# An eight-core block of attention and feed-forward: TensorE's last jump waits for the last variances, the queries of groups 2 and 3 are made ahead of the loop, and some copies of ScalarE change their place

## The chip, the cores and the metric

The program runs on the 8 cores of one Trainium2 chip. Every core computes 256 of the 2048 rows (row 8i + core), with no exchange between cores. The time is the device time of the slowest core in microseconds. A profiled execution has a span, from the first to the last instruction of a core, and its own time, which is a little longer.

## The reference

```python
def _L0_attn_ref(x_bld, Wq, Wkv_down, Wk_up, Wv_up, Wout):      # 16 heads of 64, latents of 32
    q_blhd = jnp.einsum('bld,dhk->blhk', x_bld, Wq)
    latent_bll = jnp.einsum('bld,dc->blc', x_bld, Wkv_down)
    k_blhd = jnp.einsum('blc,chk->blhk', latent_bll, Wk_up)
    v_blhd = jnp.einsum('blc,chk->blhk', latent_bll, Wv_up)
    attn = jnp.einsum('bqhd,bkhd->bhqk', q_blhd, k_blhd) / 8     # causal mask, then softmax
    y_blhd = jnp.einsum('bhqk,bkhd->bqhd', attn, v_blhd)
    return jnp.einsum('bqhd,hdo->bqo', y_blhd, Wout)
def _L0_ffn_ref(hidden_states, W, b, lora_down, lora_up, down_aux, up_aux):
    lilora_weight = up_aux @ (lora_up @ (lora_down @ down_aux))
    return hidden_states @ W.T + b + hidden_states @ lilora_weight.T
x = x + _layernorm(_L0_attn_ref(_layernorm(x), ...))             # x is 1 x 2048 x 128, float32
x = x + _layernorm(_L0_ffn_ref(_layernorm(x), ...))
```

## The kernel before

**Start.** The rows, the keys (four chunks of 512 tokens, as x and as its transpose), the attention weights in two halves and late weights come in by DMA, all but two transfers issued by SP. TensorE runs matmuls on the identity while it waits: `WARM_UP = (9, 5, 4)` of them in three places. `join_queries(b)` (line 1013) multiplies Wq by Wk_up for half b of the heads, and ScalarE copies the result to `A` (line 480). `queries(step)` (line 999) gives the queries in latent space: step 0 is head group 0, step 1 group 1, step 2 groups 2 and 3 together. ScalarE and VectorE split them into a high and a low float16 part (`queries_hi`, line 485, and `queries_lo`, line 735). Group 0 is spread to the four partition quarters by TensorE. Groups 1 to 3 go by way of DRAM: SP writes `q_scratch` and reads it back as `qstack` in four transfers a group (`ship_queries`, lines 363 and 368).

**Keys.** For chunk c: `key_latents` (968) and `latents_by_token` (975) on TensorE; `key_stats` (713, 716) on VectorE; the inverse deviation on GpSimd (383, 385); `latents(c)` (723) on VectorE; `keys_hi` (471) on ScalarE; `keys_lo` (730) on VectorE; `stack_keys` (982) on TensorE; `keys_stacked` (475) on ScalarE. Units 0 to 2 need chunk 0, unit 3 and 4 chunk 1, units 5 and 6 chunk 2, units 7 and 8 chunk 3.

**The loop.** Four groups of four heads make nine units each, 36 in all; unit n takes one or two key tiles with 256 score columns a head. TensorE computes `scores` (836, 843), two or three units ahead; ScalarE the exponentials (424), 1.0 us for a whole unit; TensorE `values` (860, and 864 for the sums of the narrow tiles); VectorE adds the wide tiles to `acc` (588 to 593). A ring of 7 `probs` buffers lies between. At unit 4 of a group TensorE adds `acc` of the group before to its denominators (`denominators`, 871), and VectorE divides at unit 5 (`normalise`, 538 to 545). Each engine follows its own list, written out in `between(n)` and in the order of the calls; PSUM's eight banks are shared by hand, which is why some steps wait for others.

**The bound.** Gram products (1045, 1046), a chain of small products (801) and VectorE's `bound_of_rows` (552 to 566) show whether softmax may go without a maximum. `worst` is transposed by TensorE after unit `WORST_UNIT` = 15 (898), which waits for `y_norm` of group 0 since it uses that group's bank. `bound()` writes the flag, on which every engine branches after the loop; with these inputs the short branch is taken.

**The tail** (`pe_tail`, lines 939 to 957). The LoRA product goes through `t1` (940), `t2` (945), `w_sum` (942, 947) and `w_eff` (949), each copied by ScalarE; `project` (809) gives the attention's output; VectorE and ScalarE do the layer norms; two transfers write the rows. After the branch every engine jumps to the common end and sends a semaphore (the DRAIN of line 159); GpSimd releases all when each has come.

## Time and profile before

| | |
|---|---|
| time, 3 runs | 81.24, 81.49, 84.28 us; median 81.49 |
| the profiled execution | 81.34 us; span of its slowest core, number 7: 79.4 us |
| spans of the eight cores | 78.5, 76.1, 78.8, 75.6, 77.7, 77.7, 76.9, 79.4 us |
| busy on core 7 | TensorE 64.4 us (81%), VectorE 53.8 (68%), ScalarE 46.4 (58%) |
| chain that ended last | TensorE 48%, VectorE 17%, DMA 12%, ScalarE 10%, issue 6% |
| granted clock, mean | 0.919 on core 7 to 0.975 on core 6 |

The shares are means over a start that waits for DMA, a loop and a tail. Since the time is that of the slowest core, the eight spans have to be read one by one: the cores run the same program and differ by 3.8 us.

### The profile page before, as it was taken

What the parts mean: (1) busy time and instruction counts of PE and PEld (TensorE: products, weight loads), DVE (VectorE), ACT (ScalarE), POOL (GpSimd) and SP (SyncE); (2) the same over time, 40 slices, a digit from 0 to 9 for tenths busy, and PEclk for the clock granted to TensorE, in tenths of its full rate; (3) what the DMA queues carried; (4) which work ended last, traced back from release to release, by engine and by line L of the source; (5) the groups of instructions that cost most, each with busy time, mean ns of one, the idle gap of its engine ahead of it and who ended that gap; (6) DMA issues with size and microseconds to landing.
All of it is one profiled execution on the core that took longest, in us unless ns stands there. A gap on an engine that the chain in (4) does not pass through costs nothing.

```text
span 79.4 us, 3547 instructions; the slowest of 8 cores (75.6 to 79.4 us)
## 1 busy us (share of the span) xinstructions
PE 64.4 (81%) x1551; PEld 46.1 (58%) x1551; DVE 53.8 (68%) x174; ACT 46.4 (58%) x72; POOL 7.0 (9%) x23
## 2 busy tenths in 40 slices
PE   2976847999987959999999659999999999977000
PEld 2966644445635746657777328776876795844000
DVE  1005073489638279179999999999999973777910
ACT  1501104456797567299999339997899874034100
POOL 4001305006560000000000000000000000000000
PEclk9999995557999999999999999999999999999555
DMA  1999889996022000003233100000000000000020
GB/s 18 174 158 158 116 225 340 271 365 237 19 79 61 4 0 8 0 8 132 72 94 87 32 0 8 0 8 0 8 8 0 8 0 12 0 0 0 8 76 6
DMA packets 4307, 5.57 MB, mean 70 GB/s; under 512 B 448, under 2 KB 2880, under 8 KB 4288
## 3 DMA queue, kind: packets, MB, share of 16 engines
q1 hardware_dynamic: 4000, 4.64, 21.8%
q10 hardware_dynamic: 288, 0.66, 4.3%
q8 instruction: 14, 0.23, 1.1%
q14 instruction: 5, 0.04, 0.2%
HBM read 4.77 MB, written 0.52 MB: 67 GB/s over the span
## 4 chain that ended last, share of the span: by engine, by line
PE 48%; DVE 17%; DMA 12%; ACT 10%; issue 6%; DVEq 1%; SPq 0%; ACTq 0%
DMA xk<-x_keys 12%; PE PS L843 12%; PE PS L860 11%; ACT probs L424 5%; DVE acc L593 4%; PE PS L999 4%; PE PS L864 3%; PE PS L809 2%; PE PS L836 2%; PE PS L871 2%; PE PS L982 2%; PE PS L968 1%; PE PS L1013 1%; PE PS L793 1%; PE PS L989 1%
## 5 line engine op out<-in xcount | busy, mean ns | idle before, releaser
L424 ACT ACTIVATE probs<-PS 128x1024 f32<-128x1024 f32 (+1 forms) x36 | 33.4, 1002 | 4.2 <-PE PS L843 4.0
L593 DVE TENSOR_TENSOR acc<-acc,probs 128x320 f32<-128x320 f32 (+7 forms) x54 | 24.9, 529 | 0.2 <-DVE acc L588 0.2
L860 PE MATMUL PS<-probs,lat 128*32 128x256 f32 (+15 forms) x512 | 25.1, 280 | 0.0
L843 PE MATMUL PS<-qstack,kstack 128*32 128x512 f16 (+7 forms) x384 | 21.4, 318 | 0.0
L860 PEld LDWEIGHTS PS<-probs,lat 128*32 128x32 f32 x512 | 14.6, 110 | 4.2 <-issue 0.2
L864 PE MATMUL PS<-probs,ones 128*32 128x112 f32 (+8 forms) x240 | 10.0, 224 | 0.0
L843 PEld LDWEIGHTS PS<-qstack,kstack 128*32 128x32 f16 x384 | 8.4, 97 | 2.2
L836 PE MATMUL PS<-unseen,ident_b 128*32 128x128 bf16 (+1 forms) x144 | 8.7, 217 | 0.8 <-DMA qstack<-q_scratch 0.6
L995 PE MATMUL PS<-ident 128*128 128x128 f32 x36 | 6.5, 347 | 1.6 <-POOL ident L392 1.6
L995 PEld LDWEIGHTS PS<-ident 128*128 128x128 f32 x36 | 5.9, 255 | 1.7 <-POOL ident L392 1.6
L836 PEld LDWEIGHTS PS<-unseen,ident_b 128*32 128x32 bf16 x144 | 4.2, 96 | 4.6 <-DMA qstack<-q_scratch 0.9
L864 PEld LDWEIGHTS PS<-probs,ones 128*32 128x32 f32 x240 | 6.4, 111 | 0.0
L713 DVE BATCH_NORM_STATS2 k_stats<-xk 128x6 f32<-128x128 f32 x16 | 3.5, 279 | 2.8 <-DMA xk<-x_keys 2.8
L730 DVE TENSOR_TENSOR k_parts<-lat,k_parts 128x256 f16<-128x256 f32 x4 | 1.7, 425 | 4.5 <-ACT k_parts L471 4.5
L385 POOL TENSOR_TENSOR k_rstd<-k_rstd,pow_half 128x4 f32<-128x4 f32 x4 | 4.1, 1033 | 0.3
L591 DVE TENSOR_TENSOR acc<-probs 128x480 f32<-128x480 f32 x6 | 3.9, 651 | 0.0
L735 DVE SCALAR_TENSOR_TENSOR q_parts<-PS,q_parts 128x256 f16<-128x256 f32 (+1 forms) x3 | 1.5, 513 | 3.2 <-ACT q_parts L485 3.2
L743 DVE BATCH_NORM_STATS2 r_stats<-early_sb 128x6 f32<-128x128 f32 x2 | 0.6, 277 | 4.6 <-DMA early_sb<-early 4.6
L999 PE MATMUL PS<-xlnT,A 128*128 128x256 f32 x8 | 3.2, 536 | 0.3 <-ACT xlnT L496 0.3
L1013 PE MATMUL PS<-wqk_sb 128*128 128x64 f32 x16 | 2.2, 283 | 1.3 <-DMA wqk_sb<-wqk 1.3
L475 ACT COPY kstack<-PS 128x512 f16<-128x512 f16 x4 | 2.3, 586 | 1.3 <-PE PS L982 1.2
L982 PE MATMUL PS<-ident,k_parts 128*128 128x128 f16 x16 | 1.8, 243 | 1.6 <-DVE k_parts L730 1.6
(112 smaller groups left out, 68.4 us busy)
## 6 DMA issues: line engine op xcount, KB each, us to landing
xk<-x_keys SPq DMA_DIRECT2D x4, 256.0 KB, 9.1
late_sb<-late SPq DMA_DIRECT2D x1, 923.0 KB, 10.0
xT<-x_keysT SPq DMA_DIRECT2D x3, 256.0 KB, 10.0
qstack<-q_scratch SPq DMA_DIRECT2D x12, 64.0 KB, 2.2
wqk_sb<-wqk ACTq DMA_DIRECT2D x1, 384.0 KB, 9.8
wqk_sb<-wqk SPq DMA_DIRECT2D x1, 384.0 KB, 11.7
xT<-x_keysT ACTq DMA_DIRECT2D x1, 256.0 KB, 6.0
q_scratch<-q_parts SPq DMA_DIRECT2D x1, 256.0 KB, 2.5
```

What stands on the lines that cost most here:

```text
L385: nc.gpsimd.tensor_tensor(dst, dst, pow_half[:, 0:dst.shape[-1]], ALU.pow).then_inc(rstd_rdy, 1)
L424: nc.scalar.activation(probs[:, n % RING, :, 0:HALF * halves].rearrange("p h (b n) -> p b h n", n=HALF), slot(n)[:, 0:halves, :, :], ACT.E ...
L591: ins = nc.vector.tensor_tensor(total, probs[:, (n - 1) % RING, heads, STEP:ROWS], part, ALU.add)
L593: ins = nc.vector.tensor_tensor(total, total, part, ALU.add)
L713: last = nc.vector.bn_stats(k_stats[:, t, :], xk[:, t, :])
L836: nc.tensor.matmul(mask_strips(n, part, masked), ident_b[:, part], unseen[:, None, None, :].to_broadcast([P, HG, len(masked), STEP]), star ...
L843: last = nc.tensor.matmul(slot(n)[part, b, :, first - HALF * b:end - HALF * b], kstack[:, place(kt), part], qstack[:, g, :, rows], start=( ...
L860: last = nc.tensor.matmul(y_cols(g, h, STEP * kt, ROWS), lat[:, place(kt), 0:LD], probs[:, n % RING, h, at:at + w], start=(kt == 0), stop= ...
L864: last = nc.tensor.matmul(den_cols(g, h, STEP * kt, ROWS), ones[:, :], probs[:, n % RING, h, at:at + w], start=False, stop=False, skip_gro ...
L982: last = nc.tensor.transpose(kT_cols[:, P * t:P * t + P], k_parts[:, TPC * c + t, :], ident16[:, :])
L995: nc.tensor.matmul(PS[:, WARM, 0:P], ident[:, :], ident[:, :], start=True, stop=True)
L999: last = nc.tensor.matmul(q_cols(step)[:, g - Q_STEPS[step][0], :], A[:, HG * g:HG * g + HG, :].rearrange("p h c -> p (h c)"), xlnT[:, :, ...
```

## The change

It has six parts. (1) The third warm-up is 8 matmuls instead of 4. (2) `join_queries(1)` goes ahead of `scores(0)`, and `queries(2)` from behind unit 5 to behind `scores(1)`; its copies go with it: ScalarE's `A` copy ahead of unit 0, `queries_hi(2)` behind `keys_stacked(1)`, VectorE's `queries_lo(2)` ahead of `key_stats(3)`. The bank of steps 2 and 3 changes from 6 to 1, and the last chunk's latents take bank 6. (3) The key steps move: `stack_keys(1)` ahead of values 0, `stack_keys(2)` ahead of `latents_by_token(3)`; on ScalarE `keys_hi(2)` goes ahead of exponential 2, `keys_hi(3)` ahead of exponential 4, the Gram copy behind it; on VectorE `latents(3)` goes ahead of the adds of unit 1 and `key_stats(1)` ahead of `queries_lo(1)`. (4) `Z_UNIT` is 4 and `WORST_UNIT` 16, each one later; `bound()` is called ahead of the adds of unit 17 instead of behind those of 16. (5) The `t1` product and its copy move from the tail into the loop, behind values 33, with a wait for `y_norm` 3; in the tail `project` comes first, then `t2`. (6) `pe_tail` ends with a wait for `tail_var` 6, the last of the variances of the last norm.

```diff
--- before.py
+++ after.py
@@ -50,7 +50,7 @@
...
 NUNITS = NG * NU
-WARM_UP = (9, 5, 4)
+WARM_UP = (9, 5, 8)
 RING = 7
@@ -280,13 +280,13 @@
...
         kT_cols = PS[:, 6, 0:TPC * P // 2].bitcast(F16)
-        Q_BANK = (1, 5, 6, 6)
+        Q_BANK = (1, 5, 1, 1)
         wd_cols, rowsT_cols = PS[:, 5, 0:LD], PS[:, 5, 0:ROWS]
...
         def latT_cols(c):
-            return PS[:, 1 if c == NCHUNK - 1 else 0, 0:P]
+            return PS[:, 6 if c == NCHUNK - 1 else 0, 0:P]
@@ -325,7 +325,7 @@
...
         worst_cols = PS[0:1, 0, 0:P]
-        Z_UNIT, CHAIN_UNIT, WORST_UNIT = 3, 6, NU + 6
+        Z_UNIT, CHAIN_UNIT, WORST_UNIT, T1_UNIT = 4, 6, NU + 7, NUNITS - 3
@@ -439,8 +439,6 @@
...
             nc.scalar.activation(warm[:, :], eps[:, :], ACT.Sqrt)
-            act.wait_ge(t1_ps, 1)
-            nc.scalar.copy(t1[:, :], t1_cols).then_inc(t1_rdy, 1)
             act.wait_ge(t2_ps, 1)
@@ -501,25 +499,25 @@
...
             latents_copied(2)
+            queries_in_latents(1)
             act_attention(act, [0])
             keys_hi(1)
-            queries_in_latents(1)
             act_attention(act, [1])
             keys_stacked(1)
+            queries_hi(2)
             latents_copied(3)
-            act_attention(act, [2])
             keys_hi(2)
-            act_attention(act, [3])
+            act_attention(act, [2, 3])
             keys_stacked(2)
+            keys_hi(3)
+            act_attention(act, [4])
             act.wait_ge(gram_ps, 1)
             nc.scalar.copy(gram[:, :, :], gram_cols.rearrange("p (g c) -> p g c", g=NG + 1)).then_inc(gram_rdy, 1)
-            act_attention(act, [4])
-            keys_hi(3)
             act_attention(act, [5])
             keys_stacked(3)
-            act_attention(act, [6])
-            queries_hi(2)
-            act_attention(act, range(7, NUNITS))
+            act_attention(act, range(6, NUNITS))
+            act.wait_ge(t1_ps, 1)
+            nc.scalar.copy(t1[:, :], t1_cols).then_inc(t1_rdy, 1)
             act.wait_ge(flag_rdy, 1)
@@ -575,6 +573,8 @@
...
                 between(n)
+                if n == WORST_UNIT + 1:
+                    bound()
                 if wide_adds_of(n):
@@ -597,8 +597,7 @@
...
                     bound_of_rows()
-                if n == WORST_UNIT + 1:
-                    bound()
+
@@ -764,22 +763,22 @@
...
             queries_lo(0)
+            key_stats(1)
             queries_lo(1)
-            key_stats(1)
             stack_queries(range(HG // 2, HG))
...
             keys_lo(1)
+            queries_lo(2)
             key_stats(3)
...
             def between(n):
-                if n == 2:
+                if n == 1:
                     latents(3)
+                elif n == 2:
                     keys_lo(3)
-                elif n == 6:
-                    queries_lo(2)
@@ -845,7 +844,7 @@
...
-        def pe_attention(pe, between):
+        def pe_attention(pe, before, between):
             def values(n):
@@ -880,6 +879,7 @@
...
                     scores(pe, scored)
+                before(n)
                 if n == 0:
@@ -892,6 +892,9 @@
...
                     chain_grams(pe)
+                if n == T1_UNIT:
+                    pe.wait_ge(y_norm, NG - 1)
+                    nc.tensor.matmul(t1_cols, ld_sb[:, :], da_sb[:, :], start=True, stop=True).then_inc(t1_ps, 1)
                 if n == WORST_UNIT:
@@ -901,6 +904,7 @@
...
         def pe_general(pe):
+            pe.wait_ge(t1_rdy, 1)
             pe.wait_ge(y_norm, NG - 1 + RT)
@@ -937,12 +941,11 @@
...
         def pe_tail(pe):
-            nc.tensor.matmul(t1_cols, ld_sb[:, :], da_sb[:, :], start=True, stop=True).then_inc(t1_ps, 1)
-            pe.wait_ge(exp_done, NUNITS)
-            nc.tensor.matmul(w_sum_cols, ident[:, :], fw_sb[:, :], start=True, stop=False)
             project(pe, range(NG - 1, NG))
...
             nc.tensor.matmul(t2_cols, lu_sb[:, :], t1[:, :], start=True, stop=True).then_inc(t2_ps, 1)
+            pe.wait_ge(exp_done, NUNITS)
+            nc.tensor.matmul(w_sum_cols, ident[:, :], fw_sb[:, :], start=True, stop=False)
             pe.wait_ge(t2_rdy, 1)
@@ -955,13 +958,14 @@
...
                 nc.tensor.matmul(f_cols(s), x1T[:, s, :], w_eff[:, :], start=True, stop=True).then_inc(f_ps, 1)
+            pe.wait_ge(tail_var, 3 * RT)
...
                 if c == NCHUNK - 1:
-                    pe.wait_ge(A_rdy, 2)
+                    pe.wait_ge(kstack_rdy, 2)
                 elif c > 0:
@@ -978,6 +982,8 @@
...
                     pe.wait_ge(kstack_rdy, c)
+                if c == 2:
+                    pe.wait_ge(latT_rdy, NCHUNK)
                 for t in range(TPC):
@@ -1034,35 +1040,37 @@
...
             key_latents(2)
+            join_queries(1)
             scores(pe, 0)
             scores(pe, 1)
-            join_queries(1)
+            pe.wait_ge(A_rdy, 2)
+            queries(2)
...
             def gram_products():
-                pe.wait_ge(latT_rdy, NCHUNK)
                 for h in range(H):
...
+            def before(n):
+                if n == 0:
+                    stack_keys(1)
+
...
                 if n == 0:
-                    stack_keys(1)
                     latents_by_token(2)
...
                 elif n == 1:
+                    stack_keys(2)
                     latents_by_token(3)
-                    stack_keys(2)
                 elif n == 2:
+                    pe.wait_ge(q_lo, len(Q_STEPS))
                     gram_products()
...
                     stack_keys(3)
-                elif n == 5:
-                    pe.wait_ge(kstack_rdy, NCHUNK)
-                    queries(2)
-
-            pe_attention(pe, between)
+
+            pe_attention(pe, before, between)
             pe.wait_ge(flag_rdy, 1)
...
             with pe.If(flag):
```

TensorE around the start of the loop, with what each waits for; first before (836 and 843 are scores, 1013 is `join_queries`, 860 values, 982 `stack_keys`):

```order
L968 MATMUL PS<-xT,wd 32x128 x3
L836 MATMUL PS<-unseen,ident_b 32x4x16 [waits unseen_rdy,kstack_rdy,q_stacked0]
L836 MATMUL PS<-unseen,ident_b 32x4x16 x3
L843 MATMUL PS<-qstack,kstack 32x512 x8
L836 MATMUL PS<-unseen,ident_b 32x4x16 [waits kstack_rdy]
L836 MATMUL PS<-unseen,ident_b 32x4x16 x3
L843 MATMUL PS<-qstack,kstack 32x512 x4
L1013 MATMUL PS<-wqk_sb 128x64 [waits wqk_in1]
L1013 MATMUL PS<-wqk_sb 128x64 x3
L836 MATMUL PS<-unseen,ident_b 32x4x2x16 [waits exp_done,kstack_rdy,ones_rdy]
```

The same place in the changed kernel (its lines are a few off: 1019 is `join_queries`, 1005 `queries`, 835 and 842 scores, 972 `key_latents`):

```order
L972 MATMUL PS<-xT,wd 32x128 x3
L1019 MATMUL PS<-wqk_sb 128x64 [waits wqk_in1]
L1019 MATMUL PS<-wqk_sb 128x64 x3
L835 MATMUL PS<-unseen,ident_b 32x4x16 [waits unseen_rdy,kstack_rdy,q_stacked0]
L835 MATMUL PS<-unseen,ident_b 32x4x16 x3
L842 MATMUL PS<-qstack,kstack 32x512 x8
L835 MATMUL PS<-unseen,ident_b 32x4x16 [waits kstack_rdy]
L835 MATMUL PS<-unseen,ident_b 32x4x16 x3
L842 MATMUL PS<-qstack,kstack 32x512 x4
L1005 MATMUL PS<-xlnT,A 128x256 [waits A_rdy]
L1005 MATMUL PS<-xlnT,A 128x256
L835 MATMUL PS<-unseen,ident_b 32x4x2x16 [waits exp_done,kstack_rdy,ones_rdy]
```

The product of the second weights moved ahead of the first scores, and the queries of groups 2 and 3 took the place that it had.

VectorE ahead of its first adds in the changed kernel (712 and 715 are `key_stats`, 722 `latents`, 729 `keys_lo`, 734 `queries_lo`):

```order
L739 CAST qstack<-PS 128x512 [waits spread_ps]
L712 BN_STATS k_stats<-xk 128x6 [waits x_in2]
L712 BN_STATS k_stats<-xk 128x6 x3
L715 BN_AGGR k_mv<-k_stats 128x2 [waits dve_chain]
L715 BN_AGGR k_mv<-k_stats 128x2 x3
L722 TENSOR_TENSOR lat<-PS,k_rstd 128x256 [waits rstd_rdy,lat_ps]
L729 TENSOR_TENSOR k_parts<-lat,k_parts 128x4x64 [waits k_hi]
L734 SCALAR_TENSOR_TENSOR q_parts<-PS,q_parts 128x512 [waits q_hi]
L712 BN_STATS k_stats<-xk 128x6 [waits x_in3]
L712 BN_STATS k_stats<-xk 128x6 x3
L715 BN_AGGR k_mv<-k_stats 128x2 [waits dve_chain]
L715 BN_AGGR k_mv<-k_stats 128x2 x3
```

The 512-column step of `queries_lo` (734) stands ahead of the last four statistics; before it stood between the adds of unit 5 and those of unit 6.

TensorE at the end of the changed loop and in its tail (859 and 863 are values and sums, 897 the `t1` product, 870 `denominators`, 808 `project`, 946 `t2`, 948 and 950 `w_sum`, 952 `w_eff`):

```order
L897 MATMUL PS<-late_sb 4x128 [waits y_norm]
L859 MATMUL PS<-probs,lat 32x112 [waits exp_done]
...
L870 MATMUL PS<-acc,ones 32x256 [waits wide_added]
...
L808 MATMUL PS<-Z,yT 128x128 [waits y_norm] x2
L946 MATMUL PS<-t,late_sb 50x128 [waits t1_rdy]
L948 MATMUL PS<-late_sb,ident 128x128 [waits exp_done]
L950 MATMUL PS<-late_sb,t 128x128 [waits t2_rdy]
L952 MATMUL PS<-w_sum,center 128x128 [waits w_sum_rdy]
L955 MATMUL PS<-ident,x 128x128 [waits x1_rdy] x2
L960 MATMUL PS<-w_eff,x1T 128x128 [waits w_eff_rdy,x1T_rdy]
L960 MATMUL PS<-w_eff,x1T 128x128 [waits x1T_rdy]
L1076 UNCONDITIONAL_BRANCH [waits tail_var]
```

The `t1` product moved ahead of values 34 and the last denominators, `project` now precedes the weights' products, and the jump waits for `tail_var`.

## Rows read from the trace of the kernel before

**Rows 1.** Cores: span, mean granted TensorE clock (1 is full speed).

```profile
core 1: 76.1 us, clock 0.974
core 2: 78.8 us, clock 0.959
...
core 7: 79.4 us, clock 0.919
```

**Rows 2.** Core 7 by stretch: length, PE, PEld, DVE, ACT, POOL busy, clock, DMA, GB/s.

```profile
12.00:14.00 2.00, 1.47 (x5) 1.01 (x5) 0.64 (x2) 1.01 (x3) 1.09 (x2) 0.50 1.00 343
```

**Rows 3.** Core 7, timeline: start us, us, instruction, idle before it.

```profile
8.51 1.16 PE L995 MATMUL PS<-ident 128*128 128x128 f32 x8
...
10.95 1.14 PE L1013 MATMUL PS<-wqk_sb 128*128 128x64 f32 x8 [1.28 <-DMA wqk_sb<-wqk]
...
12.27 0.69 PE L1024 MATMUL PS<-ident,xln 128*128 128x128 f32 x2 [0.19 <-DVE xln L747]
...
19.38 1.10 PE L1013 MATMUL PS<-wqk_sb 128*128 128x64 f32 x8
```

**Rows 4.** Core 1, timeline of the same steps.

```profile
11.17 1.00 PE L1013 MATMUL PS<-wqk_sb 128*128 128x64 f32 x8
...
12.01 0.39 PE L1024 MATMUL PS<-ident,xln 128*128 128x128 f32 x2
...
17.62 1.10 PE L1013 MATMUL PS<-wqk_sb 128*128 128x64 f32 x8
```

**Rows 5.** Core 7, start of the loop, timeline.

```profile
19.26 1.02 ACT L424 ACTIVATE probs<-PS 128x1024 f32<-128x1024 f32 x1 [0.28 <-PE PS L843]
...
22.57 1.03 ACT L424 ACTIVATE probs<-PS 128x1024 f32<-128x1024 f32 x1
...
34.28 0.69 DVE L735 SCALAR_TENSOR_TENSOR q_parts<-PS,q_parts 128x512 f16<-128x512 f32 x1 [2.25 <-ACT q_parts L485]
```

**Rows 6.** Core 7, the chain that ended last: start us, us, what.

```profile
32.56 1.07 PE PS L999 x4
...
37.02 1.08 ACT probs L424
...
74.28 0.22 DVE r_mv L656 x2
```

**Rows 7.** Core 7, group 1 to the third division, columns as in rows 2.

```profile
38.10:63.90 25.80, 24.22 (x846) 17.68 (x842) 25.05 (x68) 22.05 (x24) 0.00 (x0) 1.00 0.09 25
```

**Rows 8.** Core 1, the same stretch.

```profile
36.40:61.90 25.50, 23.74 (x841) 17.34 (x836) 24.99 (x68) 21.98 (x24) 0.00 (x0) 1.00 0.10 25
```

**Rows 9.** Core 2, a part of the stretch, and the whole of it.

```profile
41.60:45.00 3.40, 1.43 (x48) 0.85 (x44) 3.30 (x9) 0.89 (x2) 0.00 (x0) 1.00 0.25 64
...
36.30:64.40 28.10, 25.86 (x843) 19.02 (x839) 25.31 (x67) 22.23 (x24) 0.00 (x0) 0.94 0.09 23
```

**Rows 10.** Core 7, end of the loop and tail, timeline.

```profile
66.35 0.16 PEld L871 LDWEIGHTS PS<-acc,ones 128*32 128x32 f32 x8 [0.41 <-DVE acc L593]
...
68.70 0.49 DVE L545 TENSOR_TENSOR yT<-PS,rden 128x128 f32<-128x128 f32 x2
...
69.53 0.61 PE L809 MATMUL PS<-Z,yT 128*128 128x128 f32 x4
```

**Rows 11.** Core 7, line 159, the common end: duration ns, first and last start us.

```profile
L159 PEldq DRAIN  x1: 33/33/33, 76.2 to 76.2; - x1
L159 DVEq DRAIN  x1: 23/23/23, 78.1 to 78.1; - x1
L159 SPq COMPARE_BRANCH  x1: 33/33/33, 79.0 to 79.0; - x1
```

**Rows 12.** Core 7, TensorE's branches: ns min/median/max, first and last start.

```profile
L1068 PEldq COMPARE_BRANCH  x2: 85/1658/3231, 67.9 to 72.9; - x2
```

**Rows 13.** Core 7, the DMA queues between 76.6 and 78.4 us.

```profile
q8 instruction: 1, 0.02, 4.0%
```

**Rows 14.** Core 1: the end of VectorE.

```profile
L159 DVEq DRAIN  x1: 23/23/23, 75.9 to 75.9; - x1
```

**Rows 15.** Core 1: the two output transfers.

```profile
DMA to landing us min/median/max: 1.8/1.8/1.9
```

## The prediction

> **What bounds the kernel now.** I began with the list of the cores, since the time is that of the slowest: cores 1, 2 and 7 span 76.1, 78.8 and 79.4 us [rows 1]. All sums are made against the profiled execution, 81.34 us, which is 1.9 us more than core 7's span; the median of the three runs is 0.15 us higher, and I let that stand. Then I read the stretches of core 7 and core 1 side by side. At the start core 7 ran with a granted clock of 0.50, the 1.2 GHz level, from 12 us on [rows 2]. Before it fell, TensorE had done its 1.16 us of warm-up from 8.51 us and then waited 1.28 us for the attention weights [rows 3]. Core 1 had no such wait, and its clock stayed up.
>
> In the loop the chain of waits walks over TensorE, but that is a half-truth. From the first adds of group 1 to the third division VectorE is busy 25.05 of 25.8 us on core 7 [rows 7] and 24.99 of 25.5 on core 1 [rows 8]. It has almost no air there, so a wait taken from TensorE in this stretch is worth only what VectorE idles: 0.75 us on core 7 and 0.5 on core 1, but 2.8 on core 2, where TensorE worked 1.43 us of 3.4, waiting for the queries of group 2 from DRAM; the mean clock of the whole stretch is 0.94 there [rows 9]. What opens the stretch is exponential 10, started at 37.02 us [rows 6]. Last comes the end, where three engines report at line 159: TensorE at 76.2, VectorE at 78.1, SP (which waits for the output) at 79.0 us [rows 11].
>
> **The change, part by part.**
>
> *Four more warm-ups.* Four matmuls took 1.16 us, about 1.0 until the next could start. On core 7 they fit into the wait of 1.28 us: cost 0. On core 1 the weights' product follows the warm-up without a wait [rows 4]: cost 1.0, at most; nothing, where another DMA is late anyway. The gain is the clock. From the transpose of the rows to the second half's product it took 19.38 - 12.27 = 7.11 us on core 7 [rows 3] and 17.62 - 12.01 = 5.61 on core 1 [rows 4]: 1.5 us, which core 7 gets if the clock stays up. I take all of it; the ends are 0 and 1.5.
>
> *Queries 2 and 3 ahead.* On TensorE this costs almost nothing before the loop: `join_queries(1)` of 1.1 us now fills the pause before the first scores, and `queries(2)`, 1.07 us, takes its old place. Removed at unit 5 are these 1.07 us on the chain [rows 6], and VectorE's 2.25 us of waiting ahead of `queries_lo` [rows 5]. The price is in the queues of the other two. ScalarE makes `queries_hi(2)` only behind exponential 1 and `keys_stacked(1)`, and VectorE's `key_stats(3)` and `latents(2)` stand behind `queries_lo(2)`. From the start of exponential 0 I add what stands in the chain: exponentials, key copies and `queries_hi` some 3.4 us, `queries_lo` 0.7, statistics 1.3, `latents(2)` 0.4, `keys_hi(2)` 0.3: exponential 2 starts 6.1 us after exponential 0, against 22.57 - 19.26 = 3.3 before [rows 5]. This loses 2.8 us. It is won back, as `keys_hi(2)` and `keys_hi(3)` no longer stand behind an exponential (0.9 each), exponentials 2 to 5 are ready to run one behind the other, and unit 5's queries are gone. Going on in this way, exponential 10 starts about 16.2 us after exponential 0, where it was 37.02 - 19.26 = 17.8 [rows 5, 6]: a gain of 1.6. I take 1.5; the ends are 0 (all gains eaten by the late keys) and 2.7 (both 0.9s and half of 1.8 us around unit 5).
>
> *The waits at units 15 and 18.* The round trip by way of DRAM starts some 12 us earlier, so the DMA wait goes; `worst` has one unit more for `y_norm`, which still comes late, since VectorE does. By the stretch this saves what is above the 25.5 us of core 1: 0.3 on core 7, 0 on core 1, 28.1 - 25.5 = 2.6 on core 2 [rows 7 to 9]. `bound()` keeps its place between the same adds of VectorE, Z later has a unit of slack: 0 each, covered by VectorE's queue.
>
> *t1.* It must wait for group 2's division, and values 34 and the last denominators stand behind it. The denominators waited 0.41 us for VectorE's adds [rows 10]; by the loop's pace (25.5 us for some 25 units) values 34 take about 0.95 us, behind a `t1` of 0.2 that comes only with the division, and the adds that the denominators want, one unit's work of VectorE, end about 0.9 us after the same division. So they come 0.3 late. In the tail `project` starts when the first half of `yT` is there, at 68.70 + 0.28 = 69.0, not at 69.53 behind the weights' products [rows 10]: 0.5 gained, and the weights' chain leaves the rows' chain alone, 0.1. Net gain 0.3.
>
> *The jump.* TensorE's branch took 3.23 us from 72.9 [rows 12], and between 76.6 and 78.4 one packet of 16 KB ran on the instruction queue, 4% of 16 engines [rows 13], so more than half of that time on one engine; there the output's last descriptors must wait. SP's output came 0.9 us after VectorE's report; on core 1 both transfers took under 1.9 us [rows 15] and VectorE's report at 75.9 was the last [rows 14]. With the jump at 74.28 + 0.22 = 74.5 us [rows 6], this packet comes behind the output. Then TensorE reports at 74.5 + 3.3 = 77.8, SP before 78.0, and VectorE at 78.1 is last: 0.9 gained on core 7. On core 1 and 2 nothing is gained, and if their branch takes up to 0.3 longer, TensorE is last: I charge 0.2. The Trainium skill (Runtime: NRT & Kernel Launch, Instruction fetch mechanics) says that a taken branch to a page not yet loaded must fetch it before the engine goes on; the branch's length agrees with it. By that page alone the later jump would be a pure loss, and the sum for core 7 0.9 higher.
>
> **Sum.** Core 7: 79.4 - 1.5 (clock) - 1.5 (exponential 10) - 0.3 (stretch) - 0.3 (tail) - 0.9 (end) = 74.9. Core 2: 78.8 + 1.0 - 1.5 - 2.6 - 0.3 + 0.2 = 75.6. Core 1: 76.1 + 1.0 - 1.5 - 0.3 + 0.2 = 75.5. So the slowest core is another one, at 75.6, and the time 75.6 + 1.9 = 77.5. Of eight cores the slowest counts, and what was slow by chance on one will be on another: I add 0.5, about the gap of 0.6 between cores 2 and 7. **Forecast 78.0 us.**
>
> **Rivals.** *The clock falls in the new gap* (0.27). With exponential 2 at 6.1 us TensorE has nothing to do for 2 to 2.7 us before `stack_keys(2)`; core 2's wait of 2.0 us [rows 9] was followed by such a fall, with 0.94 as the mean clock of 28.1 us, core 7's of 1.3 too. Against it: other waits near 2 us pass without. A core that falls loses what core 7 lost, 1.5 us: 79.5 us. Also by the Trainium skill (TensorE: Matmul & The Clock Gate, HAM oscillation) idle stretches between bursts bring the lower clock back.
>
> *The late keys eat the gain* (0.14): `keys_lo(2)` comes late enough that exponential 10 is no earlier. Then 78.0 + 1.5 = 79.5, and with the warm-ups or a fallen clock on top, to 81.
>
> *Slower* (0.05), one mechanism: the gap before `stack_keys(2)` drops the clock, and the loop's first units run at 1.2 GHz while they are TensorE-bound, so that 3 us are lost instead of 1.5, on a core that also pays the warm-ups (1.0) and has no gain from the keys: core 2 without its fall in the middle is 78.8 + 1.0 + 3.0 + 0.2 = 83.0, and 84.9 us in all. It decides if that gap is clearly longer than core 2's 2.0 us.
>
> *The jump as last report* (0.04): TensorE's page comes late and the report at 77.8 slips behind 78.1 on the slowest core; 78.5.
>
> *The forecast's own case* (0.50), with the loop's gain and no fall on the slowest core: 76.9 to 79.2.
>
> **How the numbers follow.** The low end, 76.9, is the sum with 0.6 more from the queries and nothing added for chance; the high end 80.4 takes in the two rivals at 79.5 and half of what they may add. A difference of under 2% is about what cannot be told from none here; 2% below 81.49 is 79.9. Faster: 0.50 + 0.04, and three quarters of 0.27, a third of 0.14 together 0.79, lowered to 0.73, since a start that depends on DMA can go either way. Slower 0.05, the rest 0.22.
>
> **What would show it.** Right: a clock of 1.0 on all cores from 12 to 18 us; 16 us from exponential 0 to 10, with a gap between 1 and 2; no DMA wait for `qstack`; 25.5 us in the stretch; `project` at the division; output transfers of 1.9 us everywhere. Wrong: a clock of 0.50 behind that gap, an exponential 10 that starts 17.8 us after 0, VectorE idle over 1 us in the stretch, or TensorE as the last to report.

## The result, and the profile after

The changed kernel takes 80.93 us (median of 20 runs, 79.58 to 84.65), the kernel before 81.83 us beside it. The ratio is 0.986, 95% interval 0.9815 to 0.9905: a gain of 1.4%, under the 2% from which the prediction counts a change and far from the forecast 4%, and 80.93 is above the range. (The medians of this paragraph hold all runs; ratios, and the times and mean or slowest cores given further down, leave out those in which one half of the chip was disturbed.)

The list of the cores of the profiled execution (80.97 us), which answers to [rows 1]:

```profile
core 1: 78.9 us, clock 0.933
...
core 5: 75.1 us, clock 0.967
...
core 7: 76.6 us, clock 0.952
```

Core 7 lost 2.8 us of span, but core 1 now spans 78.9. The early part on core 7, ScalarE's timeline (start us, us, instruction), against [rows 5, 6]:

```profile
17.23 1.02 ACT L424 ACTIVATE probs<-PS 128x1024 f32<-128x1024 f32 x1 [0.22 <-PE PS L842]
...
23.15 1.93 ACT L424 ACTIVATE probs<-PS 128x1024 f32<-128x1024 f32 x2
...
34.60 1.94 ACT L424 ACTIVATE probs<-PS 128x1024 f32<-128x1024 f32 x2 [0.27 <-PE PS L842]
```

Exponential 0 starts at 17.23 and exponential 2 at 23.15, 5.9 us behind it. The last row holds exponentials 9 and 10, so exponential 10 starts at 35.5: 18.3 us after exponential 0, against 17.8 before and 16.2 forecast. On core 5 the same takes less:

```profile
16.90 1.02 ACT L424 ACTIVATE probs<-PS 128x1024 f32<-128x1024 f32 x1 [0.22 <-PE PS L842]
...
33.38 2.86 ACT L424 ACTIVATE probs<-PS 128x1024 f32<-128x1024 f32 x3 [0.29 <-PE PS L842]
```

Here exponential 10 is the second of three, at 34.3: 17.4 us. What sets cores 7 and 5 apart is the clock. TensorE's timeline of core 7, and core 7 by stretch (length, busy PE, PEld, DVE, ACT, POOL, clock, DMA, GB/s):

```profile
23.76 0.40 PE L988 MATMUL PS<-ident,k_parts 128*128 128x128 f16 x4 [2.40 <-DVE k_parts L729]
```

```profile
21.00:24.90 3.90, 1.46 (x38) 0.93 (x34) 3.40 (x15) 2.06 (x3) 1.41 (x2) 1.00 0.31 97
24.90:28.30 3.40, 3.40 (x86) 2.89 (x82) 2.91 (x9) 2.19 (x6) 0.00 (x0) 0.50 0.27 48
```

TensorE waits 2.40 us ahead of `stack_keys(2)`, works 1.46 us of 3.90, and behind that runs at 0.50 (1.2 GHz) for 3.4 us. This happened on cores 1, 2, 3 and 7; the other four had the same wait of 2.40 us and kept 1.00. And VectorE's timeline of core 7 shows what the wait consists of:

```profile
20.61 0.69 DVE L734 SCALAR_TENSOR_TENSOR q_parts<-PS,q_parts 128x512 f16<-128x512 f32 x1 [1.61 <-ACT q_parts L483]
21.22 0.86 DVE L712 BATCH_NORM_STATS2 k_stats<-xk 128x6 f32<-128x128 f32 x4
22.12 0.38 DVE L715 BATCH_NORM_AGGREGATE k_mv<-k_stats 128x2 f32<-128x6 f32 x4
22.41 0.39 DVE L722 TENSOR_TENSOR lat<-PS,k_rstd 128x256 f32<-128x256 f32 x1
23.27 0.42 DVE L729 TENSOR_TENSOR k_parts<-lat,k_parts 128x256 f16<-128x256 f32 x1 [0.47 <-ACT k_parts L469]
```

VectorE idles 1.61 us for `queries_lo(2)` and only then does the statistics, which were ready to be done.

From group 1's adds to the third division, against [rows 7 to 9], core 7:

```profile
36.55:61.85 25.30, 24.62 (x856) 18.35 (x845) 24.87 (x67) 22.54 (x24) 0.00 (x0) 1.00 0.02 5
```

It is 25.3 us on every core. The end, core 1: the reports at line 159 (duration ns, first and last start), TensorE's branch, the two outputs, against [rows 11, 12, 14, 15]:

```profile
L159 DVEq DRAIN  x1: 22/22/22, 78.4 to 78.4; - x1
L159 PEldq DRAIN  x1: 32/32/32, 78.5 to 78.5; - x1
L159 SPq COMPARE_BRANCH  x1: 33/33/33, 78.5 to 78.5; - x1
```

```profile
L1076 PEldq COMPARE_BRANCH  x2: 85/1718/3351, 68.8 to 75.0; - x2
```

```profile
DMA to landing us min/median/max: 2.1/2.2/2.2
```

Three engines report within 0.1 us of each other on core 1, within 0.5 on core 7. On all eight cores SP is last, and the outputs take 2.0 to 2.6 us. One trace holds eight cores, and their means by stage tell more than the slowest one. "From exp 0" leaves out when the data arrive. The two right columns are experiments below.

| us, mean of 8 cores | before | after | b_rest | a_order |
|---|---|---|---|---|
| start of exponential 0 | 17.1 | 17.7 | 16.6 | 18.0 |
| to exponential 2 | 3.5 | 5.9 | 3.3 | 4.0 |
| to exponential 10 | 14.5 | 12.1 | 14.5 | 11.5 |
| to the 3rd division | 27.3 | 26.3 | 27.1 | 26.7 |
| to the 4th | 3.6 | 3.9 | 3.9 | 3.9 |
| to the last result | 8.3 | 7.8 | 7.8 | 7.8 |
| to the end | 3.3 | 2.9 | 3.0 | 2.9 |
| from exp 0 to the end | 60.5 | 59.0 | 59.5 | 56.7 |
| from the rows' transpose to exp 0 (median of the cores whose clock held) | 5.5 | 6.0 | 5.5 | 6.0 |

The last row is a cost of the change that "from exp 0" hides. TensorE's timeline, core 1 of the kernel before, then core 5 of the changed one (L1019 is `join_queries(1)`, L836 and L835 open the scores of unit 0):

```profile
16.80 0.21 PE L836 MATMUL PS<-unseen,ident_b 128*32 128x64 bf16 x4 [0.48 <-DVE qstack L740]
```

```profile
15.16 1.10 PE L1019 MATMUL PS<-wqk_sb 128*128 128x64 f32 x8
16.20 0.21 PE L835 MATMUL PS<-unseen,ident_b 128*32 128x64 bf16 x4
```

The pause that the product was to fill was 0.48 us, and the product holds up the scores for 1.04, so exponential 0 comes 0.5 us later.

### The profile page after: what moved, and what is told of

The parts are those of the page before. It is cut to its first block, busy times and chain, and to the rows that moved or that the text cites. A ratio compares the mean times of both kernels' runs of the same rounds, so it can differ in the third digit from the quotient of the medians.

```text
span 78.9 us, 3563 instructions; the slowest of 8 cores (75.1 to 78.9 us)
## 1 busy us (share of the span) xinstructions
PE 66.1 (84%) x1559; PEld 48.3 (61%) x1559; DVE 53.8 (68%) x174; ACT 47.3 (60%) x72; POOL 7.1 (9%) x23
## 4 chain that ended last, share of the span: by engine, by line
DVE 40%; PE 25%; DMA 12%; issue 10%; ACT 8%; SPq 0%; DVEq 0%
DVE acc L593 19%; DMA xk<-x_keys 12%; ACT probs L424 4%; PE PS L1005 4%; PE PS L842 4%; DVE acc L591 3%; PE PS L859 2%; DVE rden L540 2%; DVE k_stats L712 2%; PE PS L988 2%; DVE den_t L536 2%; PE PS L863 2%; PE PS L1019 1%; PE PS L835 1%; PE PS L972 1%
## 5 line engine op out<-in xcount | busy, mean ns | idle before, releaser
L1001 PE MATMUL PS<-ident 128*128 128x128 f32 x44 | 8.0, 352 | 1.6 <-POOL ident L392 1.6
L1001 PEld LDWEIGHTS PS<-ident 128*128 128x128 f32 x44 | 7.3, 260 | 1.8 <-POOL ident L392 1.6
L835 PE MATMUL PS<-unseen,ident_b 128*32 128x128 bf16 (+1 forms) x144 | 8.3, 217 | 0.0
L835 PEld LDWEIGHTS PS<-unseen,ident_b 128*32 128x32 bf16 x144 | 4.0, 96 | 2.9 <-issue 0.9
L478 ACT COPY A<-PS 128x256 f32<-128x256 f32 x2 | 0.7, 373 | 4.5 <-PE PS L1019 4.5
L988 PEld LDWEIGHTS PS<-ident,k_parts 128*128 128x128 f16 x16 | 1.0, 106 | 3.6 <-DVE k_parts L729 2.9
L469 ACT CAST k_parts<-lat 128x256 f16<-128x256 f32 x4 | 1.6, 408 | 2.5 <-DVE lat L722 2.5
```

The source lines that it names most:

```text
L835: nc.tensor.matmul(mask_strips(n, part, masked), ident_b[:, part], unseen[:, None, None, :].to_broadcast([P, HG, len(masked), STEP]), star ...
L988: last = nc.tensor.transpose(kT_cols[:, P * t:P * t + P], k_parts[:, TPC * c + t, :], ident16[:, :])
L1001: nc.tensor.matmul(PS[:, WARM, 0:P], ident[:, :], ident[:, :], start=True, stop=True)
```

## The experiments

**1, 2. The jump.** Alone on the kernel before, and taken out of the changed kernel:

```diff
 # b_jump, at the end of pe_tail in the kernel before
+            pe.wait_ge(tail_var, 3 * RT)
 # a_nojump, there in the changed kernel
-            pe.wait_ge(tail_var, 3 * RT)
```

> The kernel before, with nothing but the wait for the last variances ahead of TensorE's jump. Own theory: from the end of the last result to the end of the span the eight cores took 2.4 to 4.2 us before, five of them over 3.3, and with the whole change 2.7 to 3.1 on all. So this wait alone takes about 1.0 us from five cores and adds 0.3 to three; the slowest of eight gains 0.7 of 81.8 us: ratio 0.991. Rival 1: the end is VectorE's report anyway, so nothing moves: 1.000. Rival 2: the later branch is a pure loss, since TensorE reports last: ratio 1.004 or more.

> The changed kernel without the wait for the last variances ahead of TensorE's jump. If the wait is worth what the ends of the traces show (2.4 to 4.2 us from the last result to the end of the span without it, 2.7 to 3.1 with it), the slowest core ends 0.6 us later: 81.5 us, ratio 0.993, and five of the eight cores end over 3.3 us behind the last result. Rival: the wait is worth nothing, 80.9 us, ratio 0.986.

Times: b_jump took 80.3 us in its one comparable run, the kernel before beside it 80.5, which gives no ratio; a_nojump 0.9925 (0.984 to 1.0005). They can't tell. The traces can. Reports and output landing of core 0 of a_nojump, then core 7 of b_jump:

```profile
L159 PEldq DRAIN  x1: 68/68/68, 73.7 to 73.7; - x1
...
L159 SPq COMPARE_BRANCH  x1: 33/33/33, 76.8 to 76.8; - x1
...
DMA to landing us min/median/max: 1.9/2.7/3.5
```

```profile
L159 PEldq DRAIN  x1: 33/33/33, 75.0 to 75.0; - x1
...
L159 SPq COMPARE_BRANCH  x1: 33/33/33, 75.1 to 75.1; - x1
...
DMA to landing us min/median/max: 2.3/2.3/2.3
```

Without the wait TensorE is done 3.1 us before SP, whose second output lands 3.5 us after its issue; with it, in b_jump and in the changed kernel, all outputs take 2.0 to 2.6. The mean from the last result to the end is 3.3, 3.7 and 3.6 us in the three traces without the wait, and 2.9 to 3.0 in the three with it that were compared (b_jump, after, b_rest). Six of a_nojump's cores end over 3.4 us behind their result, none of the three traces with it over 3.2. The Trainium skill (Runtime: NRT & Kernel Launch, Instruction fetch mechanics) makes the taken branch a stall; the 3.35 us above agree, but moved behind the output it costs less than it did in front of it.

**3, 4. The warm-ups.**

```diff
-WARM_UP = (9, 5, 8)      # a_warm4, the changed kernel
+WARM_UP = (9, 5, 4)
-WARM_UP = (9, 5, 4)      # b_warm8, the kernel before
+WARM_UP = (9, 5, 8)
```

> The changed kernel with 4 warm-up matmuls instead of 8 ahead of the weights' first product. Theory of the prediction: cores whose weights come in time start exponential 0 1.0 us earlier, cores that wait for the weights start no earlier and fall to a clock of 0.50 more often, 1.5 us lost; the slowest core is one of these, so the time is 1.0 us longer than the changed kernel's: ratio 0.998. Rival 1: the weights are in time nearly everywhere and four warm-ups are 1.0 us earlier for the slowest core too: ratio 0.975. Rival 2: arrival of the data sets the start, neither counts: 0.986.

> The kernel before, with 8 warm-up matmuls instead of 4 and nothing else. Theory after the first four runs: the warm-ups are nearly the whole of the change's gain. With 8 of them the mean core spans 77.2 us in the changed kernel, with 4 the same 77.2, but the slowest of the eight 78.8 against 80.6 us, so they cost the average core nothing and take away the slow tail. Then this kernel's mean core spans 77.4 us (77.5 before), its slowest 78.8 against 80.1, and the ratio is 0.984. Rival of the prediction: on cores whose weights come in time four more warm-ups cost 1.0 us, and the slowest is one of those: ratio 1.00 or more. Second rival: the gain of the warm-ups appears only with the queries ahead: 1.00.

a_warm4 1.009 (0.987 to 1.031), b_warm8 1.005 (0.991 to 1.020): my theory behind b_warm8 (0.984) fell. Alone the warm-ups bring nothing that shows. The 80.6 us against 78.8 for the slowest core, on which that theory was built, held all runs. In the comparable ones a_warm4 has 79.0 (three runs) and the changed kernel 78.1 (eight), with mean cores of 76.5 and 76.9: no worth of the warm-ups is shown there either. A trace of a_warm4 shows the worst case, core 6, TensorE's timeline and a stretch:

```profile
10.53 1.10 PE L1019 MATMUL PS<-wqk_sb 128*128 128x64 f32 x8 [2.06 <-DMA wqk_sb<-wqk]
```

```profile
11.80:25.50 13.70, 13.33 (x100) 7.47 (x104) 5.32 (x23) 5.80 (x14) 3.45 (x5) 0.50 0.61 224
```

After a wait of 2.06 us for the weights the clock stayed at 0.50 for 13.7 us, though TensorE was busy nearly throughout; exponential 0 started 9.4 us behind the rows' transpose, where 6.0 are usual. Over all traces the clock fell ahead of exponential 0 on 9 of 24 cores with four warm-ups, on 9 of 96 with eight, on none of 8 with twelve; exponential 0 started at 17.8, 17.6 and 17.9 us on the mean. So these means show neither the gain nor the cost of 1.0 us. The cost is not refuted by that: with four warm-ups the weights came later than these ended on 11 of 24 cores, but on the other 13 their product followed at once, and more warm-ups stand in its way.

**5. Filling the gap.**

```diff
             def stack_keys(c):
-                pe.wait_ge(k_lo, c + 1)
...
                 if c == 2:
                     pe.wait_ge(latT_rdy, NCHUNK)
+                    for _ in range(8):
+                        nc.tensor.matmul(PS[:, 6, 0:P], ident[:, :], ident[:, :], start=True, stop=True)
+                pe.wait_ge(k_lo, c + 1)
```

> The changed kernel, with eight matmuls of the identity (about 0.25 us each) in TensorE's wait of 2.4 us ahead of stack_keys(2). Clock theory: the granted clock stays at 1.0 behind this place on all cores (it fell to 0.5 on cores 1, 2, 3 and 7), exponential 10 starts 17.4 us after exponential 0 on all of them instead of 18.3, and the time is 80.2 us, ratio 0.980. Rival 1: the clock's fall costs nothing, as the wait is for VectorE and the slowest core is slow by its start: ratio 0.986 as the changed kernel. Rival 2: the matmuls delay stack_keys(2) themselves: 0.99.

TensorE's timeline of core 7:

```profile
20.71 2.05 PE L987 MATMUL PS<-ident 128*128 128x128 f32 x16
23.18 0.40 PE L990 MATMUL PS<-ident,k_parts 128*128 128x128 f16 x4 [0.42 <-DVE k_parts L729]
```

No clock fell behind the gap on any of the eight cores. With the gap it fell on 24 of 40 (after 4, after_again 6, a_nojump 5, a_warm4 6, a_noship 3), without it (a_order and its kin, below, and before) on none. (Core 5 of the kernel before fell elsewhere, 0.5 us behind exponential 0.) The clock theory holds, though what kept the clock up on the other 16 cores with the same wait is open. But exponential 10 came 16.9 us after exponential 0 on two cores only, on the others at 17.5 to 18.5, and the ratio is 0.989 (0.974 to 1.004): something else costs as much. One of the two, core 7, from exponential 2 to exponential 10, columns as above:

```profile
22.55:33.47 10.92, 10.46 (x349) 7.38 (x352) 9.20 (x21) 9.99 (x15) 0.95 (x1) 1.00 0.20 58
```

TensorE works 10.46 of 10.92 us here, more than any other engine.

**6. The spreading of the queries.** In the changed kernel's trace TensorE stands within `values` without a named cause, on cores 0, 4, 5 and 6. Core 0, and its DMA queues between 29.5 and 32 us (packets, MB, share):

```profile
33.20 0.23 PE L863 MATMUL PS<-probs,ones 128*32 128x48 f32 x1 [1.19 <-issue]
```

```profile
q8 instruction: 1, 0.02, 4.9%
```

One instruction packet took 4.9% of 16 times 2.5 us, 2.0 us, where 0.9 to 1.5 are usual; TensorE's idle time follows it. Beside it run the 512-byte packets that spread the queries of groups 2 and 3, 7 to 13 us behind exponential 0.

```diff
-                        sp.dma_start(qstack[LD * q:LD * q + LD, g, :, :], by_head)
+                        sp.dma_start(qstack[LD * q:LD * q + 1, g, :, :], by_head[0:1, :, :])   # step 2
+            nc.gpsimd.memset(qstack[:, 2:4, :, :], 0.0)   # GpSimd, behind key_rstd(3)
```

> The changed kernel, in which the queries of groups 2 and 3 are not spread from DRAM (one partition of each quarter is moved instead of 32, the rest is zero), so groups 2 and 3 have wrong queries. Theory: the spreading (packets of 512 bytes, 7 to 13 us behind exponential 0) slows the 16 KB packets by which TensorE's instructions come, and TensorE stands 0.3 to 1.2 us (listed as issue) on four of eight cores; without it no such idle time is left between exponential 6 and 10 on any core, and the slowest core gains 0.5 us: ratio 0.980. Rival 1: these waits stay, so they come from elsewhere (the packets of keys and late weights): ratio 0.986. Rival 2: the waits go but the time stays, since the slowest core is slow by its clock: 0.986.

The waits went: two of 0.3 us are left on eight cores, in place of up to 1.2. Three cores without such a wait and without a fall took 17.2 to 17.3 us to exponential 10, the three with a fallen clock 18.2 to 18.3: the fall costs 1.0 us. The time (0.994, 0.977 to 1.011) did not follow, and cannot be read as the price of the spreading, since the zeroing does harm of its own. GpSimd's and VectorE's timeline of core 5:

```profile
25.40 1.90 POOL L415 MEMSET qstack<- 128x2048 f16 x1
```

```profile
25.13 2.46 DVE L594 COPY acc<-probs 128x512 f32<-128x512 f32 x2
```

Two copies that take 0.75 us otherwise took 2.46 under the zeroing, and exponential 4 came 1.0 us late, of which 0.8 were caught up by exponential 8.

**7, 8. Both away, and less work.**

```diff
 # a_fill_noship_noz: a_fill_noship, and in join_values
-            for h in range(H):
+            for h in range(0, H, 8):
```

> The changed kernel with both disturbances taken away: eight matmuls in the wait ahead of stack_keys(2), and the queries of groups 2 and 3 not spread from DRAM (one partition of each quarter is moved, the rest is zero, so these groups have wrong queries). If the fallen clock and the packets of the spreading are all that sets the cores apart, exponential 10 starts 16.9 to 17.0 us after exponential 0 on all eight cores, 10.9 us after exponential 2, with no clock of 0.50 there and no wait listed as issue over 0.35 us. Rival: another cause is left, and two cores or more are over 17.4.

> The kernel of a_fill_noship, with join_values doing 2 of its 16 heads (so Z, and with it the projection, is wrong): 0.94 of its 1.08 us of TensorE's work are gone, nothing else. If TensorE's own work bounds the stretch from exponential 2 to exponential 10, it takes 10.0 us on every core instead of 10.9. Rival: ScalarE's exponentials or VectorE's adds bound it, and it stays at 10.9, or shrinks by less than 0.3.

Each ran once, so only the stages of its trace can be read. The first missed: from exponential 2 to 10 two cores took 11.1 us, the others 11.6 to 12.1, without a fall of the clock and with idle times of 0.3 us at most. Those two had an instruction packet 11.8 and 11.9 us behind exponential 0, the others 12.3 to 12.7; that such a packet is late even without the spreading is possible, but not shown. A second candidate is the zeroing itself: VectorE is busy 10.8 to 10.9 us of this stretch on all eight cores, against 9.2 to 9.4 in a_fill. With 0.94 us of matmuls less the mean went from 11.7 to 10.9, the best core whose clock held from 11.1 to 10.8. Core 2 of the second trace:

```profile
24.04:34.86 10.82, 10.17 (x321) 7.10 (x323) 10.70 (x21) 9.64 (x15) 2.64 (x2) 1.00 0.09 27
```

VectorE, stretched by the zeroing, has only 0.12 us of air here, so this pair cannot tell how much all of the 0.94 us would bring. That the time moved with TensorE's work at all, and a_fill's 10.46 of 10.92 us, speak for TensorE as the bound of the stretch where nothing disturbs it.

**9 to 12. The order on VectorE.**

```diff
             keys_lo(1)
-            queries_lo(2)
             key_stats(3)
             latents(2)
             keys_lo(2)
+            queries_lo(2)
```

> The changed kernel, with VectorE's key_stats(3), latents(2) and keys_lo(2) ahead of queries_lo(2). Own theory: TensorE's wait of 2.4 us ahead of stack_keys(2) shrinks to under 0.7 us, exponential 2 starts 4.0 us after exponential 0 (5.9 in the changed kernel); from exponential 2 to 10 TensorE needs 11.5 us (it was never idle there on core 5), so exponential 10 starts 15.5 us after exponential 0 (17.4 to 18.3 in the changed kernel), and no clock falls there. Time 79.0 us, ratio to the kernel before 0.965. Rival 1: VectorE or ScalarE take over as the bound, and exponential 10 stays at 17.4: ratio 0.98. Rival 2: the late queries hold up the gram products, exponential 10 at 16.5: 0.975.

> The changed kernel with key_stats(3), latents(2) and keys_lo(2) ahead of queries_lo(2), once more, now with the changed kernel beside it. As in the first run: exponential 10 is 15.4 us behind exponential 0 (18.1 in the changed kernel), no clock of 0.50 behind stack_keys(2), mean core 75.0 us, time 78.7, ratio to before 0.962, and 0.973 to the changed kernel. Rival: the first run was lucky in its data's arrival, and only 0.5 of these 2.2 us is real: ratio 0.98.

Core 5, VectorE's and TensorE's timeline:

```profile
18.57 0.86 DVE L712 BATCH_NORM_STATS2 k_stats<-xk 128x6 f32<-128x128 f32 x4
...
20.96 0.42 DVE L729 TENSOR_TENSOR k_parts<-lat,k_parts 128x256 f16<-128x256 f32 x1 [0.56 <-ACT k_parts L469]
21.30 0.68 DVE L734 SCALAR_TENSOR_TENSOR q_parts<-PS,q_parts 128x512 f16<-128x512 f32 x1
```

```profile
21.44 0.40 PE L988 MATMUL PS<-ident,k_parts 128*128 128x128 f16 x4 [0.43 <-DVE k_parts L729]
```

The statistics fill VectorE's idle time, TensorE's wait is 0.43 us, the clock falls behind it on no core, and exponential 10 comes 15.4 us after exponential 0 (15.8 in the second run). The ratio is 0.973 (0.955 to 0.991), the mean core 74.6 us (four runs) and 74.8 (one). On the same chip as the second one the changed kernel's mean core spans 76.6 us (six runs):

> The changed kernel itself, as the yardstick for the three beside it on the same chip: mean core 77.2 us, slowest of eight 78.8, time 80.9, ratio to the kernel before 0.986.

It gave 0.989 (0.984 to 0.9945) and 80.12 us. The second run of a_order has one time to set beside it, 78.14 us, too few for a ratio; but on the average core both runs are 1.8 to 2.0 us ahead. What the order does not mend is the start: core 1 of the second trace started exponential 0 at 21.6 us with a fallen clock. Two variants:

> The changed kernel with key_stats(3), latents(2) and keys_lo(2) ahead of queries_lo(2) on VectorE (exponential 10 came 15.4 us after exponential 0 with that), and 12 warm-up matmuls instead of 8. If more warm-ups go on taking away slow starts at no cost for the average core: mean core 74.8 us as with 8, slowest 75.8 against 76.25, time 78.0 us, ratio 0.968. Rival: these four stand in the way of weights that are already there, and each core starts exponential 0 1.0 us later: slowest 77.2, time 79.4, ratio 0.978.

> The kernel of a_order, with the spreading of group 3's queries from DRAM held back until exponential 15 is done (group 2's goes first, all four quarters). Theory: half of the packets of 512 bytes leave the stretch in which TensorE has no air, so its waits listed as issue (0.3 to 0.9 us on seven of eight cores) shrink to one on at most three cores, exponential 10 is 15.2 us behind exponential 0, and the slowest core gains 0.3 us: 78.4 us, ratio 0.958. Rival 1: the held-back packets collide with an instruction packet later, where TensorE waits for VectorE anyway: same time as a_order, 0.962. Rival 2: group 2's packets alone are enough, and the waits stay: 0.962, with the waits listed.

```diff
+                for g in groups:
+                    if g == NG - 1:
+                        sp.wait_ge(exp_done, 16)
                     for q in range(P // LD):
```

a_order12 0.971 (0.958 to 0.984), mean core 75.2; a_split 0.971 (0.961 to 0.982), mean core 74.3. Neither can be told from a_order by its ratio, and a_split's eight cores still show waits of 0.3 to 0.9 us as issue: group 2's packets are enough. These three are the fastest kernels here; each interval lies below 1, none wholly below 0.98.

**13. Everything but the queries.**

```diff
 # b_rest: the kernel before with WARM_UP (9, 5, 8), T1_UNIT, the new order of pe_tail, and
+            pe.wait_ge(tail_var, 3 * RT)
```

> The kernel before with 8 warm-up matmuls, t1 made at unit 33 and the tail's new order, and the wait ahead of the jump; the queries of groups 2 and 3, the keys, and ScalarE's and VectorE's order stay as before. Own account: the queries made ahead took 2.4 us more to exponential 2, 2.3 less from there to exponential 10, and 1.0 less up to group 2's division (the spreading of the queries no longer late). Without them this kernel loses 0.9 us against the changed one on the average core: mean core 77.1 to 77.9, ratio 0.995. Rival 1: the queries ahead are worth nothing on balance, since the clock falls they bring weigh as much: ratio 0.986. Rival 2: they are worth the whole gain: 1.005 or more, as with the warm-ups alone.

79.6 us (two runs) beside 81.1 for before and 80.1 for the changed kernel; mean core 76.3 us beside 77.2 and 76.6. The expected loss of 0.9 us against the changed kernel did not come, and rival 1 fits best: the queries ahead are worth nothing on balance. The stages show why. From exponential 0 to the end b_rest takes 59.5 us, 0.5 more than the changed kernel, since four of its cores still wait 0.7 to 2.1 us for `qstack`, and none of the changed one's; but the changed kernel has paid 0.5 us ahead of exponential 0. So its gain of 1.4% comes, as far as these few runs tell, from the parts that b_rest holds, the tail and the jump. With VectorE's order mended the rebuilding gives the 2.3 us that separate a_order from it.

## Why the prediction was wrong

**The queries: the step that failed.** "Exponential 2 starts 6.1 us after exponential 0" was right (5.9), and so was the gap. "Going on in this way, exponential 10 starts about 16.2 us after exponential 0" was not: 18.1 on the mean. It left 10.1 us from exponential 2 to 10; the best cores without any disturbance take 10.9 (a_fill), and TensorE works 10.5 us of them. The sum took what the keys and queries would free and never counted up what TensorE has to do there. On top come the fallen clock, 1.0 us on more than half of the cores, and instruction packets late by the spreading, up to 1.2 us, which I had moved forward 12 us at no charge. A gain of 1.5 became a loss of 0.1 on the mean, and of 0.3 to 0.7 on six of the eight cores. To this comes a term that the prediction put at "almost nothing before the loop": the product now ahead of the first scores costs 0.5 us on every core, since the pause that it fills was half as long as the product.

**The clock's rival** named this place, and its chance of 0.27 was too low; its price of 1.5 was too high. The slower case, 3 us from the same fall, did not occur. The late keys came near the truth on the cores with neither a fall nor a long wait for instructions (4 and 5), which took 17.3 and 17.4 us: a gain of 0.4 to 0.5.

**The warm-ups.** Core 7's clock held, as forecast; core 1's fell this time. I took the fall for a fault of core 7, to be mended, while of the 18 falls ahead of exponential 0 in all traces 17 came on cores that had waited for their weights, whichever these were. The cost of 1.0 does not show in the mean starts.

**The stretch** was right: 25.3 us everywhere, 2.8 saved on core 2, and no wait for `qstack`. **t1**: +0.3 in the loop as forecast, -0.5 in the tail for -0.6. **The jump**: -0.6 on the average core; forecast -0.9 where the packet struck, and a charge of 0.2 elsewhere, where it was 0.3 to 0.5. The outputs take 2.0 to 2.6 us everywhere and not 1.9, so the packet still delays them a little where it did not before. The rival of 0.04 did not occur: SP reports last on all eight cores, TensorE about 0.1 us ahead of it.

**The slowest core.** The sum put three cores at 74.9 to 75.6 and the slowest 0.5 above, at 76.1. Measured, the slowest core spans 78.1 us, 1.2 more than the mean core (2.0 in the kernel before: 79.2 and 77.2), while the sum's three cores have a mean of 75.3, 0.8 under the 76.1. That is some 0.4 too little. The failed step, 1.6 us, and the 0.5 ahead of exponential 0 are more than the rest of the 2.0 us; part of that came back, as the warm-ups' charge of 1.0 on two of the three cores does not show. That core 2 came out at 75.9 us for a forecast 75.6 was luck: its data let exponential 0 start 1.6 us earlier than the sum had it, and exponential 10 came 1.8 us later behind that than the sum had it.

## What to carry to other kernels

When a step is pulled ahead, put it on each queue behind what the next stage waits for, not in front: the place of one call in VectorE's order was worth more, on the average core, than the whole change. Before counting what a stage loses, add up what its busiest engine has to do there. Work that is pulled ahead brings its transfers along, and those can slow the instruction packets of the engine that is then busiest. And measure from a point that the change leaves alone: what one stage gains, the stage ahead of it may have paid. Where the time is that of the slowest of eight cores, sum the average core and add the spread measured in the runs, rather than mending the slowest.

## What the runs showed of the hardware

- After a wait of 2.40 us for VectorE TensorE's granted clock fell to 0.50 for 3.4 us on 24 of 40 cores, at 1.0 us each (a_noship); with the wait filled or cut to 0.4 us it did not (a_fill, a_order).
- TensorE's clock can stay at 0.50 for 13.7 us though TensorE is busy 13.33 of them (a_warm4, core 6).
- An instruction packet of 16 KB took 2.0 us beside many 512-byte packets, and behind it TensorE stood 1.19 us (the changed kernel, core 0); without these packets two waits of 0.3 us were left on eight cores (a_noship). By the Trainium skill (Runtime: NRT & Kernel Launch, Instruction fetch mechanics) crossing such a block is mostly hidden; this trace disagrees for the time of heavy DMA traffic.
- A zeroing of 1.90 us on GpSimd stretched two VectorE copies from 0.75 to 2.46 us (a_noship, core 5).
- TensorE's taken branch at the end took 3.2 to 3.7 us, and an output transfer that ran beside it landed after 2.9 to 3.8 us on six cores, 1.8 to 1.9 on the other two (a_nojump).
